# GNN attention layer: results gathered from unfixed rows and mended by two matmuls, marks done twelve units earlier, output bias added by VectorE

### Which function is being tuned?

```python
h = relu(layernorm(x))
q = h @ Wq.T + bq;  k = edge_h @ Wk.T + bk;  v = h @ Wv.T + bv      # k per edge
in_m   = sum(q[src] * k);  out_m = sum(q[dst] * k);  diag_m = sum(q[src] * q[dst])
att    = distance ** lam
score  = (segment_softmax(in_m) + segment_softmax(out_m) + segment_softmax(diag_m)) * att
h      = segment_sum(score * v[dst], dst)
out    = x + leaky_relu(h @ Wo.T + bo, 0.1)
```

### What does the change do?

1. Marks: units 0 to 3 and 32 to 43 (quads 0, 8, 9, 10) take two marks, units up to 87 one, units from 88 none. The work on the words is split in three parts (`PARTS`) and spread over units 88 to 95, and `place` over units 95 to 97, each piece behind a group of products.
2. The join: `state` is not mended. The gather of results no longer waits for the join, only for the stored rows and `last_i`. The join ends in 128 x 8 scores for the rows' first nodes, spread by a one-hot column (`fix_col`) over 9 x 98 columns (`fix_wide`) and sent to the rows that own the nodes by two matmuls with the one-hot `at_fix`. The ninth plane of the product marks which node has a mended score: `has_own` blanks the gathered score there, `fix_add` adds the mended one. `ends_of_rows` in the node pass finds the owner's row and column.
3. The last unit: TensorE turns the first running sum while the second still runs, the second goes into `qs_ps` and VectorE copies it (`take_last_rows`); the penalties are turned earlier, and the load of the row ends is split in two.
4. Output pass: the one-row matmuls are gone. `bias(k)`, a VectorE addition in PSUM, follows scores(k+1); `scores` has one more addition; ScalarE's copy of z waits for bias(k). VectorE's last operations are bias(13), finish(12), scores(14), finish(13), bias(14), finish(14). SyncE loads the bias over all partitions, once.

```diff
@@ -59,12 +59,14 @@
-EARLY = NM - (NCOL - 2 * QUAD)
+TWICE = (0, 8, 9, 10)
+NMU = NM - QUAD * len(TWICE)
+PARTS = 3
...
+def marks_of(u):
+
+    return (0, 1) if u // QUAD in TWICE else (u % 2,)
...
@@ SyncE, end of the edge pass
             for b in range(2):
-                sp.wait_ge(rows_out[b], 16 * (NCOL // 2))
-            sp.dma_start(ends_rows[:, :, :].rearrange("p k c -> p (k c)"), state_u[NCOL - NSUP:NCOL, P - 1, :, :]
+                sp.wait_ge(rows_out[b], 16 * (NCOL // 2 - b))
+            sp.dma_start(ends_rows[0:P - SUP, :, :].rearrange("p k c -> p (k c)"),
+                         state_u[NCOL - NSUP:NCOL - 1, P - 1, :, :]).then_inc(ends_in, 16)
+            sp.wait_ge(rows_out[1], 16 * (NCOL // 2))
+            sp.dma_start(ends_rows[P - SUP:P, :, :].rearrange("p k c -> p (k c)"), state_u[NCOL - 1, P - 1, :, :]
                          ).then_inc(ends_in, 16)
-            sp.wait_ge(ends_in, 16)
@@ GpSimd, end of the edge pass
-            pool.wait_ge(fixed_ready, 1)
-            pool.indirect_dma_start(out=state, out_offset=bass.IndirectOffsetOnAxis(ap=fix_i[:, 0:1], axis=0),
-                                    in_=fixed[:, :, :].rearrange("p k c -> p (k c)"), in_offset=None
-                                    ).then_inc(fix_out, 16)
             pool.wait_ge(edge_step, 20)
-            pool.wait_ge(fix_out, 16)
...
@@ TensorE, end of the edge pass
-            for k in range(3):
-                turn_sums(NCOL - 1, 1, k)
...
+            turn_sums(NCOL - 1, 1, 0)
+            pe.wait_ge(pens_ready, 4)
...
+            turn_last(1, t_ps)
+            turn_last(2, qs_ps[:, 1, :])
...
+            pe.wait_ge(fix_step, 5)
+            for ps, k, n in ((lg_sum, 0, QUAD), (max_sum, QUAD, H + 1 - QUAD)):
+                t = nc.tensor.matmul(ps[:, 0:n * NT], at_fix[:, :],
+                                     fix_wide[:, k:k + n, :].rearrange("p k t -> p (k t)"), start=True, stop=True)
+            t.then_inc(fix_summed, 1)
@@ VectorE, edge pass, unit
-                    if isinstance(h, int) and h == NQUAD - 1:
...
+                    k = QUAD * h + q - NMU
+                    if (k, g) == (0, 1):
+                        total_marks()
+                    if (k, g) == (0, 3):
+                        take_totals()
+                    for c in range(PARTS):
+                        if (k, g) == (1 + 2 * c, 1):
+                            open_words(c)
+                        if (k, g) == (1 + 2 * c, 3):
+                            clean_words(c)
+                        if (k, g) == (2 + 2 * c, 1):
+                            count_runs(c)
+                        if (k, g) == (2 + 2 * c, 3):
+                            count_inside(c)
...
@@ VectorE, end of the edge pass
-                nc.vector.tensor_copy(fixed[:, 0, :], best[:, :])
...
+            def spread_fix():
+
+                dve.wait_ge(fix_step, 1)
+                nc.vector.reciprocal(fixed_r[:, 0, :], fixed[:, 0, :]).then_inc(fix_step, 1)
...
+                nc.vector.tensor_tensor(fix_wide, fix_score[:, :].unsqueeze(2).to_broadcast([P, H + 1, NT]),
+                                        fix_col[:, :].unsqueeze(1).to_broadcast([P, H + 1, NT]), ALU.mult
+                                        ).then_inc(fix_step, 1)
+
+            def take_fix():
+
+                dve.wait_ge(fix_summed, 1)
+                nc.vector.scalar_tensor_tensor(out=has_own[:, :], in0=max_sum[:, (H - QUAD) * NT:(H + 1 - QUAD) * NT],
+                                               scalar=0.0, in1=has[:, :], op0=ALU.is_equal, op1=ALU.mult
+                                               ).then_inc(fix_step, 1)
...
         def edges_done(eng):
 
             for b in range(2):
                 eng.wait_ge(rows_out[b], 16 * (NCOL // 2))
+            eng.wait_ge(edge_step, 20)
+
+        def fix_done(eng):
+
             eng.wait_ge(carry_turned, 1)
             eng.wait_ge(cfac_ready, 1)
-            eng.wait_ge(fix_out, 16)
-            eng.wait_ge(edge_step, 20)
...
+            eng.wait_ge(fix_step, 8)
@@ output pass
-                for j in range(0, wide, GRP):
-                    n = min(GRP, wide - j)
-                    nc.tensor.matmul(z_ps[:, b, j:j + n, :], ones[:, :], bo_sb[:, 0:n, :], start=True, stop=False)
...
+                nc.vector.tensor_tensor(score_m[:, b, 0:n, :], score_m[:, b, 0:n, :], fix_add[:, bass.ds(at, n), :],
+                                        ALU.add).then_inc(step[4], 1)
...
+            def bias(k, w, b):
+                n = tiles(k)[1]
+                dve.wait_ge(z_ready, k + 1)
+                nc.vector.tensor_tensor(z_ps[:, b, 0:n, :], z_ps[:, b, 0:n, :],
+                                        bo_sb[:, None, :].to_broadcast([P, n, F]), ALU.add).then_inc(z_biased, 1)
```

More of the change, by code:

```diff
@@ L78, in tiles_before, with marks_before @@
     return sum(gathered(k // NG, k % NG, j) > 0 for k in range(n % QRING, n + 1, QRING) for j in range(GRP))
+def marks_of(u):
+    return (0, 1) if u // QUAD in TWICE else (u % 2,)
+def marks_before(u):
+    return sum(len(marks_of(k)) for k in range(u))
 def need(eng, sem, n):
@@ L142, in gnn_kernel @@
         fix_i = sb("fix_i", [P, 1], I32)
+        nf = sb("nf", [P, 3])
+        at_fix = sb("at_fix", [P, P])
+        fix_col = sb("fix_col", [P, NT])
+        fix_score = sb("fix_score", [P, H + 1])
+        has_own = sb("has_own", [P, NT])
+        fix_wide = runs[:, 0:(H + 1) * NT].rearrange("p (k t) -> p k t", t=NT)
+        fix_add = bits[:, 0:H * NT].bitcast(F32).rearrange("p (t h) -> p t h", h=H)
         whole_pen = sb("whole_pen", [P, 1])
@@ L522, in first_nodes, with ends_of_rows @@
                 nc.vector.tensor_copy(fix_i[:, :], at_f[:, 0:1]).then_inc(step, 1)
+            def ends_of_rows():
+                nc.vector.tensor_scalar(nf_f[:, :], nfirst[:, 1:2], 1.0 / NT, 0.5 / NT - 0.5, ALU.mult, ALU.add
+                                        ).then_inc(step, 1)
+                nc.vector.tensor_tensor(nf[:, 2:3], own[:, 0:1], dst_i[:, TEXT:TEXT + 1], ALU.not_equal
+                                        ).then_inc(step, 1)
+                dve.wait_ge(step, 17)
+                nc.vector.tensor_copy(nf_i[:, :], nf_f[:, :]).then_inc(step, 1)
+                dve.wait_ge(step, 18)
+                nc.vector.tensor_copy(nf[:, 0:1], nf_i[:, :]).then_inc(step, 1)
+                dve.wait_ge(step, 19)
+                nc.vector.scalar_tensor_tensor(out=nf[:, 1:2], in0=nf[:, 0:1], scalar=-float(NT), in1=nfirst[:, 1:2],
+                                               op0=ALU.mult, op1=ALU.add).then_inc(step, 1)
             node_stats(0)
@@ L558, in _ @@
                     first_nodes()
+                    ends_of_rows()
         def nodes_done(eng):
@@ L580, in edge_pass @@
         "bases", "last_i", "has", "fix_i", "whole_pen", "cont_pen"))
+    nf, at_fix, fix_col, fix_score, fix_wide, fix_add, has_own = (env[k] for k in (
+        "nf", "at_fix", "fix_col", "fix_score", "fix_wide", "fix_add", "has_own"))
     idx_sb, idx_first, idx_in, qsrc, q_in, fetch_sources, fetch_results = (env[k] for k in (
@@ L898, in unit, with turn_last @@
                         turn_sums(NCOL - 2, 0, 0)
+            def turn_last(k, turned):
+                pe.wait_ge(sums_ready, NCOL - 1 + k)
+                pe.wait_ge(rows_ready, 3 * (NCOL - 1) + 1)
+                for a in range(A):
+                    t = nc.tensor.transpose(turned[:, a * P:(a + 1) * P], sums[:, 1, k, a, 1:W1], ident[:, :])
+                t.then_inc(sums_turned, 1)
             env["nodes_done"](pe)
@@ L1017, in _ @@
             take_rows(NCOL - 1, 1, 1)
-            finish_unit(NCOL - 1, 1)
+            store(NCOL - 1, 1)
             act.wait_ge(diff_ready, 1)
@@ L1263, in place, with tile_of_edge @@
+            at, low, tile, row, over, four, left, sofar = (edge_f[:, k, :] for k in range(8))
+            e_i, low_i, row_i, four_i = (edge_i[:, k, :] for k in range(4))
+            def tile_of_edge():
+                dve.wait_ge(word_step, 12 + 5 * PARTS)
                 nc.vector.tensor_tensor(has[:, :], last_f[:, 1:NN], last_f[:, 0:NT], ALU.is_gt)
-                at, low, tile, row, over, four, left, sofar = (edge_f[:, k, :] for k in range(8))
-                e_i, low_i, row_i, four_i = (edge_i[:, k, :] for k in range(4))
@@ L1369, in out_pass @@
         pool_turns = env["pool_turns"]
-        step = [sem(f"node_step{i}") for i in range(4)]
+        step = [sem(f"node_step{i}") for i in range(5)]
         hv_ready = sem("hv_ready")
@@ L1395, in _ @@
             sp.dma_start(wo_sb[:, :], env["woT"]).then_inc(wo_in, 16)
-            for j in range(GRP):
-                sp.dma_start(bo_sb[:, j, :], env["bo"]).then_inc(wo_in, 16)
+            sp.dma_start(bo_sb[:, :], env["bo"].to_broadcast([P, F])).then_inc(wo_in, 16)
             for k in range(NS):
@@ L1420, in project @@
                 need(pe, res_ready, k - 1)
-                wide = tiles(k)[1]
-                for j in range(0, wide, GRP):
```

(11 more changed lines are left out.)

223 lines of the change are left out of this document (141 added, 82 removed).

### What does the profiler show before the change?

The page is one execution under the profiler, slowest core; times in us unless marked ns, Lnnn a source line. Parts: engine busy times, 40 slices in busy tenths (PEclk is TensorE's granted clock), DMA queues, the critical chain, the costliest instruction groups (busy, mean ns, idle before and its releaser), DMA issues. The chain is left out here.

```text
span 2348.7 us, 38637 instructions
## 1 busy us (share of the span) xinstructions
PE 1789.8 (76%) x11148; PEld 1098.0 (47%) x11148; DVE 1818.6 (77%) x3163; ACT 917.7 (39%) x1931; POOL 1693.7 (72%) x1772
## 2 busy tenths in 40 slices
PE   5568888877777787778887887877777777777377
PEld 5535544444444444444554544444444444444145
DVE  7669998778878777878878777777887877888465
ACT  8124444434434334334434333444433434443121
POOL 0677777777777777777777777777777777777374
PEclk9889999989989989889889889898998999998576
DMA  6798888677767777777677777777777776773354
GB/s 232 233 289 256 271 248 268 210 222 237 229 213 232 230 232 230 228 229 232 215 218 234 220 219 228 232 231 226 230 229 229 231 229 214 235 215 115 109 164 152
DMA packets 380483, 522.46 MB, mean 222 GB/s; under 512 B 68963, under 2 KB 288625, under 8 KB 366962
## 3 DMA queue, kind: packets, MB, share of 16 engines
q1 hardware_dynamic: 288258, 228.18, 32.4%
q10 hardware_dynamic: 35664, 179.21, 21.5%
q0 software_dynamic: 56352, 112.60, 17.4%
HBM read 435.16 MB, written 84.57 MB: 221 GB/s over the span
## 5 line engine op out<-in xcount | busy, mean ns | idle before, releaser
L153 POOL DMA_INDIRECT qsrc<-q_tab,idx_sb x1661 | 1589.7, 957 | 513.6 <-issue 499.9
L829 PE MATMUL qd_ps<-onehot,window 128*128 128x128 f32 x3328 | 526.3, 309 | 138.1 <-DVE onehot L1042 132.7
L935 ACT COPY kq<-qd_ps 128x512 f32<-128x512 f32 x416 | 242.7, 583 | 852.0 <-PE qd_ps L829 831.8
L829 PEld LDWEIGHTS qd_ps<-onehot,window 128*128 128x128 f32 x3328 | 473.3, 219 | 211.7 <-issue 204.2
L1056 DVE TENSOR_TENSOR prod<-qs_ps,kq 128x1024 f32<-128x1024 f32 x416 | 506.2, 1217 | 4.1 <-PE qs_ps L838 2.6
L818 PE MATMUL k_ps<-ea_sb,wk_sb 128*128 128x512 f32 x832 | 492.1, 677 | 12.7 <-DMA ea_sb<-in_ea 12.7
L838 PE MATMUL qs_ps<-ident,qsrc 128*128 128x128 f32 x1664 | 281.4, 296 | 287.1 <-DMA qsrc<-q_tab,idx_sb 285.4
L1052 DVE SCALAR_TENSOR_TENSOR prod<-k_ps,bk_col,kq 128x512 f32<-128x512 f32 x416 | 310.2, 746 | 129.0 <-PE lg_ps L807 117.9
L838 PEld LDWEIGHTS qs_ps<-ident,qsrc 128*128 128x128 f32 x1664 | 203.7, 151 | 369.7 <-issue 359.8
L807 PE MATMUL lg_ps<-prod,heads 128*32 128x384 f32 x3328 | 366.0, 513 | 1.1 <-DVE prod L1056 1.1
L929 ACT ACTIVATE kq<-k_ps,bk_col 128x512 f32<-128x512 f32 x416 | 285.6, 687 | 206.2 <-PE k_ps L818 204.8
(11 more groups left out here) (170 smaller groups left out, 1163.1 us busy)
## 6 DMA issues: line engine op xcount, KB each, us to landing
ea_sb<-in_ea ACTq DMA_DIRECT2D x104, 1024.0 KB
window<-q_tab SPq DMA_DIRECT2D x1664, 64.0 KB
state<-rows ACTq DMA_DIRECT2D x104, 576.0 KB
near_sb<-near_tab SPq DMA_DIRECT2D x104, 512.0 KB
pa_sb<-pa_tab SPq DMA_DIRECT2D x104, 258.0 KB, 8.1
qsrc<-q_tab,idx_sb POOLq DMA_INDIRECT x1661
xs<-in_x SPq DMA_DIRECT2D x15, 448.0 KB, 4.9
q_tab<-qs SPq DMA_DIRECT2D x14, 448.0 KB, 2.5
```

What stands on the lines that cost most here:

```text
L153: pool.indirect_dma_start(out=qsrc[0:n, r, j, :], out_offset=None, in_=q_tab, in_offset=bass.IndirectOffsetOnAxis(ap=idx_sb[0:n, u // QUAD ...
L829: t = nc.tensor.matmul(qd_ps[:, at], window[:, r, j, :], onehot[:, m % 2, at], start=True, stop=True)
L935: nc.scalar.copy(kq[:, m % 2, 1, :], qd_ps[:, :]).then_inc(qd_copied, 1)
```

### How long did it take before?

| | us |
|---|---|
| median of 3 runs (lowest, highest) | 2353.46 (2349.38, 2354.01) |
| the profiled execution: its own time | 2350.5 |
| its span in the profile | 2348.7 |
| busy PE, DVE, ACT, POOL | 1789.8, 1818.6, 917.7, 1693.7 |
| mean granted TensorE clock, of full | 0.878 |

### Did it help?

The edit saved 0.71% of the run time.

| kernel | median us | lowest to highest | runs |
|---|---|---|---|
| before | 2349.38 | 2347.17 to 2354.01 | 5 |
| changed | 2333.97 | 2327.64 to 2337.13 | 5 |

The ratio is 0.9929, 95% interval 0.9908 to 0.9950: 0.71% or 15.4 us faster, where 17.6 us (2335.9) were forecast. The median of before is 4.1 us lower here than the 2353.46 from which the forecast was taken, so the forecast time came out nearer than the forecast gain.

The account below looks back on a forecast made before the run. GpSimd's gather stream was taken to bound the edge loop and pace the output pass. Parts 1, 2, 4 and 5 give 19.1 us, less 1.5 in the tail: 17.6 off the 2353.46 median, 2335.9 us, range 2328 to 2343.

Parts of the forecast that it names:

- Part 1: Edge loop: words in thirds stretch gathers by d x d / 2.5 for d us; stream ends 3.2 us earlier, bounds 0 and 5.8.
- Part 2: End of edge loop: last products start 5.4 us after the last gather instead of 8.0, 2.6 us earlier, bounds 0 and 5.5.
- Part 3: Edge loop: moved and removed marks lie under the gather stream and TensorE's wait, worth 0.
- rival C: Edge loop: marks were the pace, so 20 us more go, 2315.8 us; chance 0.03.
- Part 4: Last unit's rows: one turn and one copy between the end of the sums and the store, 1.5 us earlier, bounds 0 and 2.
- Part 5: Before the output pass: result gathers follow the gather of `fix` without the join, 11.8 us earlier, lower bound 10.0.
- rival A: End of the edge loop doesn't move; only parts 4, 5 and 7 remain, 11.8 us less, 2341.7 us; chance 0.13.
- Rival D: Output pass: first results are held by something unseen and the gain is lost, 2353.5 us; chance 0.03.
- Part 6: Output pass: the join, with 6.9 us added, makes VectorE begin at least 1.2 us late, but costs 0 at the end.
- Rival B: Output pass loses its overlap, a 10.2 us round instead of 8.75 sets the pace, 12 us slower, 2365.5 us; chance 0.03.
- Part 7: Tail after step 11's landing: 32.5 us in the new order against 31.0, so 1.5 us later, bounds 1 earlier and 3 later.
- The sum: Whole kernel: 19.1 us earlier to the first result gather, 1.5 later in the tail, 17.6 us less, 2335.9 us.

Follow-up runs that it names:

- rows_as_before: The changed kernel with the last unit's rows as before, two turns and two copies: 2334.21 us, ratio 0.9948 to the kernel before.
- Join_on_path: The changed kernel, but GpSimd waits for the mended scores before it gathers results: 2344.19 us, ratio 0.9999 to the kernel before.
- Before_again: The kernel before, unchanged, measured again for a second profile: 2349.97 us, ratio 1.0003 to the kernel before run beside it.
- words_whole: The changed kernel with the work on the words at full width, but early, in units 89 and 90: 2337.28 us, ratio 0.9952 to before.

### Why was the prediction right, and where it was off?

**Part 1** held in its mechanism. The pieces stretch gathers by 2.4, 4.1 and 2.9 us in the three profiles, where d x d / 2.5 gave 2.6, and the whole operations by 5.8 and 5.3 in the two of before: 2.4 us in the means for the forecast 3.2. What the estimate left out is that the rest of the stream isn't constant. Its end moved by 9 us between executions of the same kernel, without one pause over 0.32 us. About half of that is stretched gathers, most of them beside `under` of `make_marks` and `terms` ahead of the running sums (54 of the 64 in the first profile), more or less by where each gather happens to begin. Most of the rest is the 2.3 ns of each ordinary gather. It is why this part can't be seen in any median.

**Part 2** was right in the mean (2.5 for 2.6), and its mechanism holds: with the words late the lag is 8.0, 5.2, 9.4 and 8.2 us in four profiles, without 2.7 to 4.7 in ten. That the size came out is luck. It rested on 8.0 before, where the mean of the two profiles is 6.6, and on 5.4 after, where it is 4.1.

**Part 3, rival C:** 0 stands. The 131.6 us of waits fell to 113.8 with the number of marks, and 36 fewer again bring nothing near 60 us.

**Part 4** measured 1.45 us for 1.5.

**Part 5** measured 12.3 us for 11.8. The other half microsecond is between the store and `fix`, 4.0 before and 3.5 after, also in rows_as_before. It is already there when SyncE sees the rows stored (3.30 us after the issue before, 2.75 after); its cause is open. Join_on_path shows that the term reaches the end: this refutes rival A's reading of the total only in part, since A keeps this term too; what speaks against A is that stream, lag and store together came 6.3 us earlier in the profiles, and that the late words bring stretches and lag back. Rival D is refuted: the result gathers ran with 0.30 us pauses.

**Part 6** held closely: 7.1 us for the additions (forecast 6.9), a step of 6.7 us on VectorE (6.9). The join ahead of them took 9.0 us from the stored rows (2180.52 to 2189.51) where the old 10.4 were carried over. It was expected that from the fourth step on landings would release the reciprocal; it was so from the second. `fix_wide` lengthened one result gather by 0.09 us.

Rival B's round of 10.2 us never limited the pace: a steady step waits for gathers, and the pass took the same 122.6 us.

**Part 7 is the term that was mis-sized**: "1.5 us later (bounds 1 earlier, 3 later)". The tail of the new order was computed nearly right, 32.5 from step 11's landing for 32.3, 35.8 and 33.4. What failed is what it was set against: the 31.0 us of one profile. Before_again has 27.1. The tail before has two forms, by the clock that step 12's projection gets: 3.35 us in the profile shown, 1.83 in this row of before_again.

```profile
2324.72 1.87 PE L1424 MATMUL z_ps<-bo_sb,ones 1*128 1x512 f32 x4
2326.52 1.83 PE L1427 MATMUL z_ps<-wo_sb,hvT 128*128 128x128 f32 x14
```

In before_again bias and projection of step 12 take 3.6 us from first to last, in the first profile of before 6.6: 3.0 of the 5.0 us between the two tails. By means the tail grew 3.3 us from the last result gather and 4.8 from step 11's landing, both above the bound of 3, and the edit alone costs 5.9 in the kernel before. The rule cited in part 7 was the better guide: the Trainium skill (TensorE: Matmul & The Clock Gate, Part 1) says that the clock follows how busy the array has lately been. The runs agree: in the profiles of before and after, one or two of 13 projections are at the higher clock without the one-row matmuls and five with them. The forecast weighed it as 0.8 us of a later tail; it should also have asked what the same clock had been giving the kernel before. This part of the change is a loss.

**The sum** was right for a reason that was only partly foreseen: 18.5 us to the first result (forecast 19.1), less 3.3 in the tail (1.5), 15.2 in the profiles and 12.5 to 15.4 in the medians.

### What carries over to other kernels?

A chain that stands between two streams of transfers is worth taking off the path at its full length, even if the work in it grows by 7 us beside the second stream. Before an operation is moved off an engine that has time to spare, look at what clock its neighbours get: the cheap matmuls were also what kept the dear ones fast, and the bias moved to VectorE cost 0.25% in the kernel before. And read a term of a few microseconds from at least two profiles of the kernel before; here the lag was 8.0 or 5.2 us and the tail 18.2 or 13.2, and one profile shows neither range.

### What was unexpected of the hardware?

- A GpSimd gather that starts while a VectorE operation with two SBUF inputs runs can't end before it: the stretched ones end 0.74 to 0.85 us after the operation, whatever its length (0.33 to 3.46 us). A few end up to 1.15 us after it, as in the earlier trace rows, where the one-input `bits` operation follows at once. A gather that had started before the operation isn't held: the one at 1906.17 in words_whole took 0.94 us, with the scan from 1906.29 over it.
- The length of the operation alone does nothing. In the fourteen profiles over 5000 gathers began during a product that reads one of its inputs from PSUM (1.2 us), and 176 during a reciprocal with one SBUF input (up to 1.20 us); none of them took over 0.98 us. But the int32 operation with one SBUF input (`bits` from `bits`) does hold: of seven gathers that began in it three were stretched, and each ended 0.81 or 0.82 us after it.
- The 1661 source gathers of one program ended at 2162.6, 2171.4 and 2164.2 us in three executions, with the same instructions and no pause over 0.32 us. The ordinary gather took 944 ns in two of them and 947 in the third, from start to end.
- `fix_wide`, 1.08 us with two SBUF inputs, ran from 2190.38 to 2191.46; the gather that started at 2191.24, in its last 0.22 us, took 1.03 us instead of 0.94, 0.81 us past its end. It cost 0.09 us by the same rule, since it happened to begin just after a gather.
